# Filter tiles that hold a value's two halves in different partitions, with matmuls of 48 columns

## The diff under test

A tile now has 8 image rows, 2 halves and 8 channels in its 128 partitions, and 48 groups of channels instead of 24 (24 instead of 12 for the values) along the free dimension. One matmul thus takes both halves of the pixels against the high or the low half of the weights: six matmuls of 48 columns for 8 channels (the low-by-low product is now included) instead of nine of 96 columns for 16. The scratch arrays have the halves outside the channels, so a row of a channel is stored as two runs of 260 bytes and no longer as one of 520; the tile loads keep their size and their contiguous run in each partition. Evictions keep their size (8 groups of 48 columns instead of 4 of 96). In the last tile of an image only the two rows that exist are filtered and evicted (matmuls of 16 columns), and its values are transposed for one pair of rows instead of three. The diff, cut to its core:

```diff
-TR, TC, TG = 8, 16, 24
+TR, TC, TG = 8, 8, 48
 TOUT = TR - 2
 BAND = TC * TOUT
 TILES = -(-H // TOUT)
 WP = W + 2
 Y_ROWS = (TILES - 1) * TOUT + TR
 GV = C // TC
-GPB = 4
+GPB = 8
 BANKS_T, BANKS_V = TG // GPB, GV // GPB
 GVA = CA // TC
...
-        yv_dram = nc.dram_tensor("yv_scratch", [B, Y_ROWS, C, 2, WP], f16).ap()
-        y_dram = nc.dram_tensor("y_scratch", [Y_ROWS, QK, 2, WP], f16).ap()
+        yv_dram = nc.dram_tensor("yv_scratch", [B, Y_ROWS, 2, C, WP], f16).ap()
+        y_dram = nc.dram_tensor("y_scratch", [Y_ROWS, 2, QK, WP], f16).ap()
...
-        y2 = [view(at, P, [TG, 2, WP], f16) for at in (22880, 0)]
+        y2 = [view(at, P, [TG, WP], f16) for at in (22880, 0)]
...
+        def rows_made(it, s):
+
+            return H - (TILES - 1) * TOUT if isinstance(it, int) and it == ITERS - 1 and s else TOUT
...
+        def tile_in(s, q, nr):
+
+            return acc[(s * BANKS_T + q) % 3][:, 0:GPB * BAND].rearrange("p (g r c) -> p r c g", r=TOUT, c=TC)[:, 0:nr]
+
+        def tile_out(q, low, nr):
+            return qk[:, 0:nr, low, :].rearrange("p r (c g) -> p r c g", g=TG)[:, :, :, q * GPB:(q + 1) * GPB]
...
-                        dst = y_dram[bass.ds(first_row, LOAD_ROWS), c0:c1, :, :].rearrange("r p s w -> p r (s w)")
+                        dst = y_dram[bass.ds(first_row, LOAD_ROWS), :, c0:c1, :].rearrange("r s p w -> p r s w")
                     else:
-                        dst = yv_dram[bass.ds(b, 1), bass.ds(first_row, LOAD_ROWS), c0 - QK:c1 - QK, :, :]\
-                            .rearrange("b r p s w -> p (b r) (s w)")
+                        dst = yv_dram[bass.ds(b, 1), bass.ds(first_row, LOAD_ROWS), :, c0 - QK:c1 - QK, :]\
+                            .rearrange("b r s p w -> p (b r) s w")
                     if c1 - c0 == P:
-                        sp.dma_start(dst, ystage[:, buf, :, :, :].rearrange("p r s w -> p r (s w)")).then_inc(stored, 16)
+                        sp.dma_start(dst, ystage[:, buf, :, :, :]).then_inc(stored, 16)
                     else:
                         for half in range(2):
-                            sp.dma_start(dst[:, half * HALF:(half + 1) * HALF, :],
-                                         ystage[half * CB:(half + 1) * CB, buf, 0:HALF, :, :].rearrange("p r s w -> p r (s w)"))\
+                            sp.dma_start(dst[:, half * HALF:(half + 1) * HALF],
+                                         ystage[half * CB:(half + 1) * CB, buf, 0:HALF, :, :])\
                                 .then_inc(stored, 16)
...
-                src = y_dram[bass.ds(k * TOUT, TR), :, :, :].rearrange("r (c g) s w -> (r c) g (s w)", c=TC)
-                dst = y2[s].rearrange("p g s w -> p g (s w)")
+                src = y_dram[bass.ds(k * TOUT, TR), :, :, :].rearrange("r s (c g) w -> (r s c) g w", c=TC)
+                dst = y2[s]
...
-                sp.dma_start(y2v[s].rearrange("p g s w -> p (g s w)"),
+                sp.dma_start(y2v[s].rearrange("p g w -> p (g w)"),
                              yv_dram[bass.ds(b, 1), bass.ds(k * TOUT, TR), :, :, :]
-                             .rearrange("b r (c g) s w -> (b r c) (g s w)", c=TC)).then_inc(v_loaded[s], 16)
+                             .rearrange("b r s (c g) w -> (b r s c) (g w)", c=TC)).then_inc(v_loaded[s], 16)
...
-            def taps(bank, tile, g_in, g_band):
+            def taps(bank, tile, g_in, g_band, nr):
 
                 for i in range(GPB):
                     n = 0
                     for dx in range(3):
-                        for y_low, w_low in ((0, 0), (0, 1), (1, 0)):
-                            last = nc.tensor.matmul(bank[:, i * BAND:(i + 1) * BAND], tile[:, g_in + i, y_low, dx:dx + W],
-                                                    bands[:, w_low, g_band + i, dx, :], start=n == 0, stop=n == 8,
+                        for w_low in range(2):
+                            last = nc.tensor.matmul(bank[:, i * BAND:i * BAND + nr * TC], tile[:, g_in + i, dx:dx + W],
+                                                    bands[:, w_low, g_band + i, dx, 0:nr * TC], start=n == 0, stop=n == 5,
                                                     skip_group_check=True)
                             n += 1
...
-                last.then_inc(t_full, 1)
+                last.then_inc(t_full, 1 if rows_made(it, s) == TOUT else PAIRS_T)
...
-                    transpose_pair(b, it, s, rp)
+                    if rp < rows_made(it, s) // 2:
+                        transpose_pair(b, it, s, rp)
...
                         v_tile(b, it, s, b + 1, units[0:2])
-                        transpose_pair(b, it, s, 2)
...
-    masks = ((p % TC == n % TC) & (p // TC - n // TC == d)).astype(np.float32)
+    masks = ((p % TC == n % TC) & (p // (2 * TC) - n // TC == d)).astype(np.float32)
...
```

More of the change, by code:

```diff
@@ L151, in conv_kernel @@
         ystage = view(12480, P, [NB, LOAD_ROWS, 2, WP], f16)
-        y2v = [view(22880 + s * GV * 2 * WP * 2, P, [GV, 2, WP], f16) for s in range(2)]
+        y2v = [view(22880 + s * GV * WP * 2, P, [GV, WP], f16) for s in range(2)]
         table = view(12288, HQK, [2, 2, 2 * W], f16)
@@ L158, in conv_kernel @@
         wcol = view(27648, P, [TG + GV, TAPS])
-        masks = view(28944, P, [3, BAND])
+        masks = view(30240, P, [3, BAND])
         band_sum = rows_sp[:, :].bitcast(f32).rearrange("p (g n) -> p g n", n=BAND)
@@ L302, in halves, with value_in, value_out @@
                 body((j, 1))
[L304 to L314, removed]
+        def rows_made(it, s):
[4 more added lines that the diff above has]
+            return qk[:, 0:nr, low, :].rearrange("p r (c g) -> p r c g", g=TG)[:, :, :, q * GPB:(q + 1) * GPB]
+        def value_in(s, q, nr):
+            return acc[(s * BANKS_V + q) % 2][:, 0:GPB * BAND].rearrange("p (g r c) -> p r c g", r=TOUT, c=TC)[:, 0:nr]
+        def value_out(q, low, nr):
             if q * GPB < GVA:
-                v = vrow[:, :, low * CA:(low + 1) * CA].rearrange("p r (c g) -> p r c g", g=GVA)
+                v = vrow[:, 0:nr, low * CA:(low + 1) * CA].rearrange("p r (c g) -> p r c g", g=GVA)
                 return v[:, :, :, q * GPB:(q + 1) * GPB]
-            v = vrow[:, :, 2 * CA + low * CB:2 * CA + (low + 1) * CB]
+            v = vrow[:, 0:nr, 2 * CA + low * CB:2 * CA + (low + 1) * CB]
             return v.rearrange("p r (c g) -> p r c g", g=GV - GVA)
@@ L360, in _ @@
                 sp.dma_start(dst, src).then_inc(const_loaded, 16)
-            for r in range(TR):
+            for r in range(2 * TR):
                 sp.dma_start(wcol[r * TC:(r + 1) * TC].rearrange("p g t -> p (g t)"), w_dw).then_inc(taps_in, 16)
@@ L367, in store_zeros @@
             def store_zeros(dst):
-                dst = dst.rearrange("r c s w -> (r c s w)").rearrange("(p n) -> p n", p=P)
+                dst = dst.rearrange("r s c w -> (r s c w)").rearrange("(p n) -> p n", p=P)
                 sp.dma_start(dst, zero_px[:, 0:dst.shape[1]]).then_inc(y_zeroed, 16)
@@ L626, in _ @@
             pool.wait_ge(const_loaded, 16 * N_CONST)
-            pool.wait_ge(taps_in, 16 * TR)
+            pool.wait_ge(taps_in, 16 * 2 * TR)
             pool.wait_ge(consts_made, 1)
@@ L722, in tile_high @@
             def tile_high(b, it, s, banks):
-                k = b * TILES + it * 2 + s
+                k, nr = b * TILES + it * 2 + s, rows_made(it, s)
                 for q in banks:
@@ L727, in tile_high @@
                     act.wait_ge(tile_full, 2 * BANKS_T + k * BANKS_T + q + 1)
-                    nc.scalar.activation(tile_out(q, 0), tile_in(s, q), ACT.Copy).then_inc(qk_hi, 1)
+                    nc.scalar.activation(tile_out(q, 0, nr), tile_in(s, q, nr), ACT.Copy).then_inc(qk_hi, 1)
             def value_high(b, it, s, q):
-                k = b * TILES + it * 2 + s
+                k, nr = b * TILES + it * 2 + s, rows_made(it, s)
                 if q == 0:
@@ L734, in value_high @@
                 act.wait_ge(v_full, 2 * BANKS_V + k * BANKS_V + q + 1)
-                nc.scalar.activation(value_out(q, 0), value_in(s, q), ACT.Copy).then_inc(v_hi, 1)
+                nc.scalar.activation(value_out(q, 0, nr), value_in(s, q, nr), ACT.Copy).then_inc(v_hi, 1)
             def z_pair(b, it, s, rp):
@@ L897, in qk_taps @@
                     pe.wait_ge(qk_split, k * BANKS_T + q + 1)
-                    taps(acc[(s * BANKS_T + q) % 3], y2[s], q * GPB, q * GPB).then_inc(tile_full, 1)
+                    taps(acc[(s * BANKS_T + q) % 3], y2[s], q * GPB, q * GPB, rows_made(it, s)).then_inc(tile_full, 1)
             def gram_tile(b, it, s, n_rows):
@@ L923, in value_taps @@
                 pe.wait_ge(v_split, k * BANKS_V + q + 1)
-                taps(acc[(s * BANKS_V + q) % 2], y2v[s], q * GPB, TG + q * GPB).then_inc(v_full, 1)
+                taps(acc[(s * BANKS_V + q) % 2], y2v[s], q * GPB, TG + q * GPB, rows_made(it, s)).then_inc(v_full, 1)
             def transpose_pair(b, it, s, rp):
@@ L1239, in tile_low @@
             def tile_low(b, it, s, banks):
```

(14 more changed lines are left out.)

## What the kernel has to compute

```python
def _L0_conv_ref(x, w_qkv, w_dw, temperature, w_proj):
    qkv = jnp.einsum('bchw,oc->bohw', x, w_qkv)
    qkv = lax.conv_general_dilated(qkv, w_dw, window_strides=(1, 1), padding='SAME', feature_group_count=3 * c, ...)
    q, k, v = jnp.split(qkv, 3, axis=1)
    ...
    attn = jnp.einsum('bhcn,bhdn->bhcd', _l2norm(q), _l2norm(k)) * temperature[None]
    out = jnp.einsum('bhcd,bhdn->bhcn', softmax(attn), v)
    return jnp.einsum('bchw,oc->bohw', out.reshape(b, c, h, w), w_proj)

x = x + _L0_conv_ref(_gn(x), w_qkv, w_dw, temperature, w_proj)
x = x + _L1_conv_ref(_gn(x), weights, bias)
```

## Baseline

| | |
|---|---|
| time, median of 3 (lowest to highest) | 6163.94 us (6154.13 to 6164.61) |
| the profiled execution's own time | 6149.86 us |
| its span | 6148.2 us |
| PE busy | 5553.8 us (90%), 88338 matmuls |
| weight loads (PEld) busy | 4778.6 us (78%) |
| DVE, ACT, POOL busy | 3781.6, 2914.8, 1667.9 us |
| DMA | 1297.09 MB in 1087707 packets, mean 211 GB/s; 885249 packets under 2 KB, 116017 under 512 B |
| q1, the queue of nearly all loads and stores | 1061504 packets, 73.5% of 16 engines' span |
| L888, the filter's matmuls | 57024, busy 2587.4 us |
| a q/k turn of two tiles | 32.0 us (its tile load is issued at 911.8 us, the next turn's at 943.8 us) |
| mean granted TensorE clock | 0.971 |

### One profiled run, no edit

One profiled execution on the slowest core, in us unless ns is written; L12 is line 12 of the kernel. 1 busy time (PEld: TensorE's weight loads), 2 busy tenths in 40 slices (PEclk: granted clock), 3 DMA queues, 4 the chain that ended last, 5 costly groups with the idle time before them and its releaser, 6 DMA issues. The chain is left out here.

```text
span 6148.2 us, 226620 instructions
## 1 busy us (share of the span) xinstructions
PE 5553.8 (90%) x88338; PEld 4778.6 (78%) x88338; DVE 3781.6 (62%) x7960; ACT 2914.8 (47%) x6260; POOL 1667.9 (27%) x1682
## 2 busy tenths in 40 slices
PE   0899999998999899988999899989999999977787
PEld 0688878887888788877888788878887788867777
DVE  6565665566556665665566665665566665555666
ACT  0453444444444444344444444444434454457777
POOL 7102620074005500461016300650046103721111
PEclk8999999999999999999999999999999999989999
DMA  5797789777987789778977798778867895579998
GB/s 154 192 219 201 209 196 218 203 216 178 222 218 194 192 218 219 195 192 194 222 199 204 180 221 206 207 184 215 221 193 191 216 220 161 168 227 290 303 299 284
DMA packets 1087707, 1297.09 MB, mean 211 GB/s; under 512 B 116017, under 2 KB 885249, under 8 KB 1067649
## 3 DMA queue, kind: packets, MB, share of 16 engines
q1 hardware_dynamic: 1061504, 1187.94, 73.5%
q0 software_dynamic: 25600, 100.67, 5.6%
HBM read 774.16 MB, written 514.22 MB: 210 GB/s over the span
## 5 line engine op out<-in xcount | busy, mean ns | idle before, releaser
L888 PE MATMUL bank<-bands,space 128*128 128x96 f16 x57024 | 2587.4, 207 | 98.3 <-issue 47.8
L888 PEld LDWEIGHTS bank<-bands,space 128*128 128x128 f16 x57024 | 2503.8, 98 | 166.9 <-issue 68.8
L1228 DVE TENSOR_TENSOR space<-bank,space 128x512 f16<-128x512 f32 (+1 forms) x1280 | 805.3, 636 | 585.2 <-ACT space L712 584.7
L712 ACT ACTIVATE space<-bank 128x512 f16<-128x512 f32 (+1 forms) x1280 | 714.5, 558 | 788.3 <-PE bank L873 387.9
L1242 DVE TENSOR_TENSOR rows_sp<-bank,rows_sp 128x384 f16<-128x384 f32 x1056 | 572.2, 555 | 716.3 <-ACT rows_sp L728 709.7
L728 ACT ACTIVATE rows_sp<-bank 128x384 f16<-128x384 f32 x1056 | 511.3, 490 | 1034.9 <-PE bank L888 1031.0
L665 POOL MEMSET space<- 128x384 f32 x8 | 3.3, 418 | 3085.0 <-DVE m L1325 3085.0
L873 PE MATMUL bank<-xa_hi,w 128*128 (+1 forms) x2048 | 617.4, 383 | 70.9 <-DVE xb L1221 62.2
L1608 ACT ACTIVATE mixed_out<-bank,shift,t_sd 128x128 f32<-128x128 f32 x1536 | 554.0, 475 | 170.6 <-PE bank L1590 111.9
L873 PE MATMUL bank<-xb,w 128*128 (+1 forms) x2048 | 614.4, 382 | 0.0
L656 POOL TENSOR_TENSOR sq<-space 128x384 f32<-128x384 f32 x512 | 422.9, 826 | 669.2 <-ACT space L746 622.1
(11 more groups left out here) (159 smaller groups left out, 8545.0 us busy)
## 6 DMA issues: line engine op xcount, KB each, us to landing
y_scratch<-space SPq DMA_DIRECT2D x768, 260.0 KB, 8.3
space<-y_scratch SPq DMA_DIRECT2D x176, 780.0 KB, 6.2
space<-y_scratch SPq DMA_DIRECT2D x88, 1560.0 KB, 7.4
space<-yv_scratch SPq DMA_DIRECT2D x176, 780.0 KB, 4.4
stage<-in_x SPq DMA_DIRECT2D x480, 256.0 KB, 4.6
zin<-z_scratch SPq DMA_DIRECT2D x64, 1536.0 KB, 7.9
out<-mixed_out POOLq DMA_DIRECT2D x64, 1536.0 KB, 9.1
z_scratch<-space SPq DMA_DIRECT2D x168, 576.0 KB, 5.1
```

Source lines behind the costliest of these rows:

```text
L712: nc.scalar.activation(ystage[:, buf, 0:nr, 0, 1:1 + W], rows(bank[:, 0:nr * W]), ACT.Copy).then_inc(y_hi, 1)
L888: last = nc.tensor.matmul(bank[:, i * BAND:(i + 1) * BAND], tile[:, g_in + i, y_low, dx:dx + W], bands[:, w_low, g_band + i, dx, :], start ...
L1228: nc.vector.tensor_tensor(ystage[:, buf, 0:nr, 1, 1:1 + W], rows(bank[:, 0:nr * W]), ystage[:, buf, 0:nr, 0, 1:1 + W], ALU.subtract).then_ ...
```

## Measured

The edit cost 19.5% of the run time.

The changed kernel took 7355.63 us (median of 4, 7337.07 to 7378.64), the kernel before 6159.03 us beside it: 1.195 times, 95% interval 1.191 to 1.199. On a second chip the ratio was 1.150 (1.146 to 1.154).

A forecast was written before the change was run, and what follows sets the result against it. The prediction took the q/k stage as bound closely by TensorE (99%) and DMA (92%), with DMA to become its limit: 390 to 1050 us added, less 80 us in the value stage, the low end giving 6475 us, range 5930 to 7000.

The forecast's parts named there:

- Slower, because DMA becomes the limit of the q/k stage: q/k stage: doubled store packets need 36.4 to 44 us of DMA in a 32 us turn; slower given 0.65.
- How this reaches TensorE: q/k stage: landing buffers release ScalarE, so the added DMA time, 390 to 1050 us over 88 turns, reaches TensorE.
- The price of a packet: q/k stores: 4608 packets a turn take 14.5 us, some 50 ns each, of which 26 ns are bytes.
- the likeliest case: q/k stores: doubling only the remaining 24 ns adds 6.9 us a turn, 390 us over 88 turns; whole kernel about 6475 us.
- the far end: q/k stores: doubling the whole packet price adds 14.5 us a turn, 1050 us over 88 turns.
- the split: q/k stores: of some 50 ns a 520-byte packet, 26 ns are bytes and the remaining 24 ns double.
- The landing times: Stores against loads: y stores take 8.3 us to land, an input load of the same size 4.6 us.
- The value stage has room: Value stage: with DMA at 76%, doubled store packets cost nothing there, and 0.9 us times 88, 80 us, comes off.
- TensorE's term: Filter matmuls: at an assumed 30 ns each, 2.6 us times 88 turns, 230 us of TensorE off.

## Review

### Why the direction was right and the size wrong

The cause of the outcome: the change stores every row of a channel as two runs of 260 bytes instead of one of 520, which doubles the store packets (by 589824 to 1651328 in all on the queue). The kernel before with that alone took 6977 us and the whole change 7015 us, on one chip where the kernel before took 6100; the whole change without it took 6014 us where the kernel before took 6104. The loss is the stores', to within half a per cent.

**Slower, because DMA becomes the limit of the q/k stage: right.** The forecast set a DMA share of 0.92 in that stage against TensorE at 99%, and expected doubled store packets to go beyond the length of a turn (two tiles). The stage went from a DMA share of 0.88 to 1.06, and its TensorE from 98% busy to 74%.

**How this reaches TensorE: right.** ScalarE's wait for stores to leave their buffers rose from 333 to 1527 us over the kernel, and evictions behind it in ScalarE's fixed order kept TensorE waiting up to 8.9 us at a time.

**The price of a packet: the step that failed.** The forecast split the 50 ns of DMA engine time that it reckoned for a 520-byte packet into 26 ns for bytes and 24 ns fixed, doubled only the fixed part (6.9 us more DMA in a turn) and took that as the likeliest case, 6475 us; it kept the full price (14.5 us, 1050 us over the kernel) as the far end. The measured turn went from 31.7 to 42.7 us, against the 36.4 taken, and its DMA engine time (length times share) from 27.9 to 45.3 us: 17.4 us more, beyond even the far end. Per added packet in the q/k stretch of an image that is (1.06 x 455 - 0.88 x 337) us x 16 engines / 46656 packets = 64 ns. On another chip, the same bytes in 260-byte instead of 520-byte runs added (1.05 x 407 - 0.83 x 332) us x 16 / 45428 = 53 ns a packet, and in 130-byte instead of 260-byte runs (1.02 x 404 - 0.79 x 324) us x 16 / 41400 = 60 ns.

It was not the split that was wrong. With the same number of q and k packets, 260 bytes instead of 520 took 26.2 instead of 39.2 ns each: 13.0 ns less, just the half of the forecast's 26. What failed is that this price, derived in a stage below its limit, was kept for a stage with nearly twice the packets. There a 260-byte packet took 43.4 ns on the same chip, and 49.7 ns in the changed kernel on the first, where one of 520 bytes had taken 44.3 ns; a 2048-byte packet of the input loads, which the change does not touch, went there from 131.8 to 187.7 ns. In that state the count set the length of the stage: 408 us with 260-byte runs, 405 us with as many of 130 bytes. The landing times that the forecast set beside this, 8.3 us for a store and 4.6 for an input load, are medians over the whole kernel; within the q/k stretch they were 8.6 and 6.8 us, much closer. What the longer records hold, work or waiting in the engine or at the memory, the trace does not tell, and that stays open.

The Trainium skill, page "DMA: Bandwidth & Descriptors", section "Why small descriptors are slow (HBM only)", tells of a fixed overhead that each packet bears whatever its size; the 324 and 404 us for the same bytes in 64 and 105 thousand packets agree with the direction. By that page's Specifications, transfers below 512 bytes are read, modified and written. If this made a short store dearer, the 260-byte packets would have taken more than nearly as many of 520; they took 13 ns less each, and the stage 325 instead of 333 us, so the trace here does not bear such a price out.

**"The value stage has room": wrong.** At a DMA share of 0.76 (0.72 over the value part of the image shown) it was taken to hide its 2304 added packets a turn. It grew from 318 to 360 us an image, a quarter of the loss. The mean hid bursts. In the kernel before, the share in 40 equal slices of 1193 to 1511 us goes from 3 to 9 tenths:

```profile
DMA  6456776786695695886986985986353978699436
```

The stores of the attention output stand in the same queue as those of the values, and ScalarE's wait for them rose from 247 to 590 us (up to 10.5 us at once), while the stage's share was still only 0.89. That the queueing behind the value stores is what made those waits is read from the order of the queue; it was not tried by itself.

**TensorE's term: right in sign, too small, and worth little.** An assumed 30 ns for a matmul of 48 columns with its weight load was 26.1 ns (144 in 3.76 us), against 42.5 before: 15.0 instead of 18.4 us a q/k turn, 7.5 instead of 9.2 us a value turn, 5 us times 88 = 440 us off TensorE, where 230 were forecast. But with the stores left long the kernel gained only 90 us of this (6014 against 6104 us). TensorE's busy time was 5184 us in that run against 5554 in the kernel before (on another chip), and its idle time before the filter's matmuls 276 us against 98; 177 against 48 of that is "issue", time in which it waited for nothing that the profile shows. The granted clock was 0.950 against 0.972 to 0.977. How the rest of the 440 us divides among such waits, the clock and the DMA at 0.83 was not measured, and the trimmed last tile of an image, for which the forecast has no term, was not run alone.

If the time of a filter matmul went by its columns alone, 48 would take half of 42.5 ns, 21.3 ns; they took 26.1, so something else sets the pace, and what it is was not separated. The Trainium skill, page "TensorE: Matmul & The Clock Gate", has two candidates. Its section "Back-to-back issue gap" has, for single matmuls, about 60 cycles, 25 ns, for up to 64 columns, and N / 2.4 + 2.5 ns for N columns, which is an estimate of 42.5 ns at 96. Both agree with the 26.1 and 42.5 ns here. The section adds that in a stream of weight loads and matmuls this counts too little at small N; in the 144 and 108 in a row here it did not. Its section "LDWEIGHTS (loading the stationary operand)" has P / 1.2 ns for P columns, an estimate of 107 ns for 128. Its section "Weight-path perf modes — Fast Weight Load (FWL) and DoubleRow" has four times that speed in theory, told for fp8, and about twice as measured: estimates of 27 and 53 ns. The 26.1 ns of a float16 pair here are near the first and half of the second.

**The whole.** 6475 us was forecast, at most 7000; 7356 were measured. The image shown lost 118 us in its q/k part and 42 in its value part, the mean image 150 (1197 over 8). The range stopped short of the forecast's own far end, 6164 + 1050 - 80 = 7134 us, and the measured time lies beyond that too. It was also too narrow for another reason: the price was not the same from chip to chip, 1.195 and 1.150 times the kernel before for the whole change on two, 1.120 and 1.144 for the stores alone on two. Each chip was measured in one sitting, so chip and hour are not separated.

### What to carry to other kernels

When a layout change splits a store's contiguous runs, count the packets, and charge each added one at least the full price of those that the trace has now, until a measurement says otherwise. A price read where the DMA engines still have room need not hold where they are full: here a 260-byte packet took 26 ns among 64 thousand in a stage and 43 ns among 105 thousand, and each added packet brought 53 to 64 ns of engine time. Compare the result with the busiest stage and not with the average, and do not trust room in a stage whose mean share is 0.72 if a buffer there waits for its store. A relief of TensorE is worth only the gap to the next limit: here 440 us less work gave 90 us, and none once DMA set the pace (7015 us for the whole change, 6977 us for the stores alone).

### What the runs showed of the hardware

- A 520-byte store packet took 39.2 ns on average and a 260-byte one 26.2 ns when a stage had 60 and 64 thousand packets in all; with 105 thousand, 43.4 ns for 260 bytes and 35.8 ns for 130.
- With 105 thousand packets, stores to DRAM in runs of 130 and of 260 bytes took the same stage time (405 and 408 us): the count set it and not the bytes.
- The kernel with 260-byte store runs alone took 6836 us on one chip and 6977 us on another, where the kernel before took 6104 and 6100 us; the whole change took 7356 and 7015 us, where the kernel before took 6159 and 6100. The kernels with short stores differ by 2% and 5% from chip to chip, the kernel before by up to 1%.
- Matmuls of 48 columns, each with a new 128x128 float16 weight load, ran at 26.1 ns each for 144 in a row at full granted clock.
- The granted clock was 0.85 in the q/k stage of the changed kernel, where TensorE was busy 74%, against 1.00 in the kernel before, where it was busy 98%.
